# VectorE's attention loop over sequences written out as straight code

**Trace summary.** The page is one execution under the profiler, slowest core; times in us unless marked ns, Lnnn a source line. Parts: engine busy times, 40 slices in busy tenths (PEclk is TensorE's granted clock), DMA queues, the critical chain, the costliest instruction groups (busy, mean ns, idle before and its releaser), DMA issues.

```text
span 1593.1 us, 43195 instructions
## 1 busy us (share of the span) xinstructions
PE 1430.4 (90%) x11021; PEld 1207.3 (76%) x11022; DVE 1102.0 (69%) x5257; ACT 973.5 (61%) x3360; POOL 980.7 (62%) x2189
## 2 busy tenths in 40 slices
PE   6999899899899899899899992499999999999998
PEld 5787677677777677677677771388888888888887
DVE  4778787787787787787787883466666666666665
ACT  4998787787787787787787890133333333333333
POOL 3666765765765765765765767355555555555554
PEclk9999999999999999999999996699999999999999
DMA  8311011011001011011011011011111111111110
GB/s 200 101 42 24 21 30 29 20 30 30 20 28 31 20 30 30 20 28 32 20 29 31 17 34 24 24 38 32 30 29 34 34 36 36 27 33 36 35 34 8
DMA packets 76329, 55.22 MB, mean 35 GB/s; under 512 B 32735, under 2 KB 69954, under 8 KB 76224
## 3 DMA queue, kind: packets, MB, share of 16 engines
q1 hardware_dynamic: 65120, 35.75, 8.5%
q0 software_dynamic: 11104, 18.44, 4.2%
HBM read 37.00 MB, written 19.03 MB: 35 GB/s over the span
## 4 chain that ended last, share of the span: by engine, by line
PE 44%; issue 20%; POOL 20%; ACT 7%; DVE 6%; DMA 1%; POOLq 1%; DVEq 0%; SPq 0%; ACTq 0%
PE bank L794 11%; PE bank L430 9%; PE bank L431 7%; PE bank L432 7%; PE bank L782 5%; POOL vn L1188 4%; ACT s_sb L1553 4%; DVE s_sb L1672 3%; PE bank L1383 2%; PE bank L1398 2%; POOL token_ids L635 1%; POOL rrms L1177 1%; POOL spare L403 1%; ACT qk_sb L1543 1%; ACT qk_sb L1544 1%
## 5 line engine op out<-in xcount | busy, mean ns | idle before, releaser
L1553 ACT ACTIVATE s_sb<-s_sb,smin 128x256 f32<-128x256 f32 (+1 forms) x1024 | 454.4, 454 | 151.5 <-DVE smin L1672 150.0
L1672 DVE CUSTOM_DVE_ANT_0 s_sb<-bank,causal 128x256 f32<-128x256 f32 (+1 forms) x1024 | 295.3, 353 | 57.0 <-issue 51.9
L1188 POOL TENSOR_TENSOR vn<-v_sb,rz 128x256 f32<-128x256 f32 x256 | 158.6, 620 | 217.0 <-DVE rz L1663 216.2
L850 ACT ACTIVATE act_sb<-bank 128x512 f32<-128x512 f32 x138 | 82.7, 599 | 256.9 <-PE bank L432 256.9
L403 POOL TENSOR_TENSOR spare<-ones 128x1 f32<-128x1 f32 x394 | 98.8, 251 | 194.7 <-DVE y_sb L924 184.3
L1398 PE MATMUL bank<-s_sb,vn 128*64 128x256 f32 (+1 forms) x2048 | 210.5, 351 | 2.1 <-POOL vn L1188 2.1
L1383 PE MATMUL bank<-qk_sb 64*128 64x256 f32 (+1 forms) x2048 | 207.5, 343 | 2.2 <-DVE v_sb L1654 2.2
L430 PE MATMUL bank<-wgu_hi,hT_hi 128*128 (+1 forms) x483 | 183.8, 380 | 24.8 <-issue 21.8
L1553 ACT ACTIVATION_READ_ACCUMULATOR s_sb<-s_sb,smin 128x1 f32 x1024 | 203.4, 199 | 0.0
L1383 PEld LDWEIGHTS bank<-qk_sb 64*128 64x128 f32 x2048 | 170.5, 192 | 39.0 <-issue 23.5
L891 DVE TENSOR_TENSOR prod_sb<-bank,act_sb 128x512 f32<-128x512 f32 x138 | 95.5, 692 | 131.7 <-PE bank L432 131.7
(11 more groups left out here) (232 smaller groups left out, 3452.4 us busy)
## 6 DMA issues: line engine op xcount, KB each, us to landing
mod_bc<-mod_table SPq DMA_DIRECT2D x32, 192.0 KB, 3.0
mod_bc<-mod_rows SPq DMA_DIRECT2D x32, 128.0 KB, 3.1
token_rows<-hrow SPq DMA_DIRECT2D x32, 128.0 KB, 2.6
token_rows<-x_all SPq DMA_DIRECT2D x32, 128.0 KB, 2.4
token_rows<-mod_bc SPq DMA_DIRECT2D x32, 128.0 KB, 2.6
stage<-in_L_attn_W_qkv_dram SPq DMA_DIRECT2D x1, 1536.0 KB, 8.0
token_rows<-cw SPq DMA_DIRECT2D x32, 48.0 KB, 1.7
ids_sb<-token_ids,place_sb POOLq DMA_INDIRECT x72, 2.7
```

The lines of the kernel that those rows point to most:

```text
L1188: pool.tensor_tensor(vn[:, j % 4].rearrange("p k (h d) -> p k h d", d=DH), v_sb[:, :, j * P:(j + 1) * P].rearrange("p k (h d) -> p k h d", ...
L1553: ins = act.activation(s_sb[:, n, cols], s_sb[:, n, cols], ACT.Exp, bias=smin[:, n, k:k + 1], scale=-1.0, accum_out=zsum[:, j % 4, k, h:h ...
L1672: ins = dve.tensor_tensor_reduce(s_sb[:, n, cols], pS[j % 2 * 2 + h][:, cols], causal[:, cols], 1.0, 3e38, ALU.add, ALU.min, smin[:, n, k: ...
```

**Starting point.**

| what | value |
| --- | --- |
| median of 3 executions (lowest, highest) | 1595.14 us (1592.12, 1597.11) |
| the profiled execution's own time | 1595.08 us |
| its span | 1593.1 us |
| busy share: PE, DVE, ACT, POOL | 90%, 69%, 61%, 62% |
| chain that ended last: PE, issue, POOL, ACT, DVE | 44%, 20%, 20%, 7%, 6% |
| VectorE's fill into `unused` (L410) | 364 times, 59 ns each, from 134.0 to 904.3 us |
| VectorE's residual (L1679): count, of these with register instructions before them | 32, 26 (from 150.6 to 895.6 us) |

**Task.**

```python
h = _layernorm(x) * (1 + ca) + sa              # modulation rows of each sequence
# attention: RMS norm, q/k/v, then
scores = jnp.einsum('bqhd,bkhd->bhqk', q, k)
scores = jnp.where(causal_mask, -jnp.inf, scores)
attn = jax.nn.softmax(scores, axis=-2)          # over the queries
z = jnp.einsum('bhqk,bkhd->bqhd', attn, v)
x = x + ga * (z @ W_o.T + b_o)
h = _layernorm(x) * (1 + cb) + sb
x = x + gb * moe(h)                             # sigmoid gate, 2 of 4 groups, top 6
```

**Patch.** VectorE's call of `each_sequence` becomes a loop of the program that builds the kernel: all 32 sequences are straight code on this engine, with the sequence number a constant. The other engines keep their loops. Lines shift by one behind the edit.

```diff
-            each_sequence(dve, sequence)
+            for b in range(NB):
+                sequence(b, b % 2)
```

**After the run.** Change in run time: -3.0%.

The changed kernel takes 1546.95 us (median of four executions, 1542.85 to 1548.86) against 1594.34 us: the ratio is 0.9699, with a 95% interval from 0.9673 to 0.9724, or 47.4 us less. Nearly all of it lies in the looped part of the attention. VectorE adds the residual once a sequence (L1679): the 25 sequences from the one of sequence 3 to the one of sequence 28 took 744.9 us before (151.0 to 895.9 us) and 694.7 us after (151.4 to 846.1 us), 29.8 and 27.8 us each. The 50.2 us between them are nearly the whole difference of the spans of the two profiled executions, 1593.1 and 1540.9 us (that of the changed kernel was its fastest, 1542.85 us). Before, the times between one residual and the next alternate: 12 that hold a turn of the loop take 31.2 to 32.9 us, 32.1 on average, and the other 13 take 27.6 to 27.9.

What follows compares the result with a forecast made beforehand. No engine was full; TensorE, nearest to it, was held partly by VectorE's idling. Over 13 passes, 2.65 us gave 34 us and 4.84 us at most 63; a gain put at 40 us made 1555 us, 1530 to 1582 in 8 of 10.

Steps and rivals of the forecast that it cites:

- the turn of the loop: VectorE's looped attention: idle 5.2 us, twice in 114 us, ahead of the reciprocal; the change removes it; faster by over 0.3%: 0.86.
- The sum: Looped attention: gain put at 40 us, from 34 us by TensorE's own wait to at most 63 us by the chain.
- two pauses of VectorE: Chain of waits in the looped attention: 2.75 us at the turn, 2.09 us some 9 us later; 4.84 us a pass.
- Both bounds: Gain over 13 passes: 34 us by TensorE's wait of 2.65 us a pass, at most 63 us by 4.84 us.
- the second piece: Chain of waits in the looped attention: 2.09 us, some 9 us after the turn, counted as removable by the change.
- The clock: TensorE's granted clock: 0.96 in the looped attention against 1.00 in the straight stretch; no separate time put on it.
- GpSimd's pauses of 3.02 us: Ahead of the scaling of the values: GpSimd's loop's own pauses, on the same chain, will take back part of the gain.
- The fills and register work of VectorE: VectorE's loop: register work goes with the turn; fills, 59 ns each, mostly overlap the instruction beside them, counted as nothing.
- The way to the other side: VectorE pausing at each fetch of straight code, four times in two sequences, loses about 10.4 us: 1655 us; slower chance 0.06.

**Why the prediction held, and where it failed.**

**The main cause.** Where one pass of the loop follows another, VectorE stands idle some 2.5 us, at each of 12 turns. With passes of 2, 4 and 12 sequences 12, 5 and 1 turns are left, and the kernel took 1595.65, 1563.56 and 1545.33 us: each turn costs 4.6 us. That is the idle time itself plus 2.0 us that follow from it: TensorE waits 2.57 us for the delayed masking, its granted clock falls, and its next attention product takes 2.78 us instead of 1.52. With every turn kept and TensorE merely given repeated work in that wait, its clock stayed at 1.00 and the kernel took 1571.65 us, 24.0 us less. So about half of the gain of 47.4 us is the clock's. Twelve turns at 4.6 us would make 55 us; why the straight code gained some 7 us less is open.

**That the turn of the loop lies on the path and its removal pays: right.** VectorE's 30.4 us of idle ahead of the reciprocal are gone, and TensorE's twelve waits for the masking of a pass's first pair with them (31.4 us in all before).

**The sum, a gain of 40 us between 34 and 63: near the 47.4 us measured, by a wrong term.** The prediction took 2.75 us at the turn and 2.09 us ahead of the masking 9 us later as two pauses of VectorE. The second is no pause: it is a wait for scores that TensorE, at the lower clock, made late. It went when TensorE was kept busy, with VectorE's loop as it was. The row said "issue", but in the straight kernel the 25.1 us that remain ahead of the masking all bear the name of TensorE's scores. As the second piece comes with the first, their sum of 4.84 us is near the 4.6 us that a turn costs. Both bounds multiply by 13 passes where there are 12 turns. From the upper one the prediction came down to 40 us for pauses of GpSimd that took nothing back, so that the sum came near is in part luck.

**The clock: seen and not priced.** The prediction quoted 0.96 against 1.00 and put no time on it. Holding the clock at 1.00 with every turn kept was worth 24.0 us.

**GpSimd's pauses of 3.02 us taking back part: wrong mechanism.** Those pauses are waits for VectorE's reciprocal and remain when GpSimd is written out. In the kernel before, GpSimd's timeline has this at the very piece of 3.02 us that ends at 452.23 us:

```profile
452.23 0.61 POOL L1188 TENSOR_TENSOR vn<-v_sb,rz 128x256 f32<-128x256 f32 x1 [2.51 <-DVE rz L1663]
```

But GpSimd does limit the changed kernel: with its loop written out too it took 1521.57 us. What went with that loop is five short instructions behind register waits and register work, 0.80 us a sequence together. GpSimd's turns cost nothing that shows, as the changed kernel, which keeps them, takes 27.7 us for a sequence with or without one.

**The fills and register work of VectorE counted as nothing: right.** With VectorE's loop kept as two passes of twelve sequences, which leaves one turn and 336 of the 364 fills, the kernel took 1545.33 us, and all straight it took 1546.95.

**The way to the other side, a pause at each fetch of straight code: not seen.** In the changed kernel VectorE's listed waits in the attention all name another engine, but for 1.0 us behind an instruction of its own. The instruction queue moved 49 packets in place of 85, although the program is longer. In the kernel before, three of its packets start between 427 and 432 us, and one of them inside VectorE's idle time of 428.7 to 431.3 us. At every turn of the kernel before and of those with passes of 4, with passes of 12 and with TensorE kept busy, 30 turns in all, one packet starts within 1 us of VectorE falling idle. The Trainium skill, page "Runtime: NRT & Kernel Launch", section "Instruction fetch mechanics", has code streamed ahead in order, and a taken branch to a far target wait for a fetch. The packets and the 2.5 us at a turn agree with it; which packet belongs to which engine these rows don't tell, and no run took the fetch away and kept the turn, so that the fetch is the cause of the idle time is likely but not shown.

**What to carry to other kernels.**

Count a loop's turns on the engine that others wait for, and price each by its idle time plus what the wait does to TensorE's clock; fewer, longer passes give the gain as well (two passes of twelve sequences did) and need less code than writing all out. Where a wait for a register value stands apart from the instruction behind it, read "issue" with suspicion: find the same instruction in a straight stretch and see whom it waits for there. The work that goes with register waits cost nothing that shows on VectorE, which has slack here, and together 0.80 us a sequence on GpSimd, which the chain runs through.

**What the runs showed of the hardware.**

After a wait of TensorE of 2.57 us its granted clock fell (means of 0.81 and 0.62 over the next two stretches of 3 us), with another wait of 0.75 us in the first of them. When repeated matmuls cut the wait to 0.41 us, with the same 0.75 us after it, the clock stayed at 1.00 in the stretch. Doing 234 matmuls for nothing made the kernel 24.0 us faster.

VectorE's idle time at a turn of its loop does not go by the length of a pass: 2.5 us with passes of 2 sequences (30.4 us in 12 turns), 2.6 us with passes of 4 (13.2 us in 5) and 2.6 us with passes of 12 (one turn).
